# Gate weight work spread over the adapter's batches, the power formed by GpSimd, y on three PSUM banks

## The chip, the cores and the metric

The kernel runs on 1 core of one Trainium2 chip. The metric is device time in microseconds (us). Engines are called PE (TensorE), DVE (VectorE), ACT (ScalarE), POOL (GpSimd) and SP (SyncE, which here only issues transfers).

## The reference

For 16 sequences of 512 tokens and 512 channels: an adapter with a residual and a layer norm, then a gated FFN in which every operand is quantized, then another residual. The weights of the adapter are chosen per sequence by `ids`.

```python
Wd, Wu = down_w[ids], up_w[ids]                       # [16,512,128], [16,128,512]
z = relu(x @ Wd + bd)
y = x + z @ Wu + bu
h = (y - mean(y)) * rsqrt(var(y) + 1e-5) * g + b      # layer norm over 512 channels

h    = act_qdq(h)                                     # 16 bits, one scale for the whole tensor
up   = act_qdq(h @ dequant(w_up).T)                   # [16,512,1536]
gate = act_qdq(h @ dequant(w_gate).T)
gate = act_qdq(gate * u16(sigmoid(gate)))
out  = x + act_qdq(gate * up) @ dequant(w_down).T
```

`act_qdq` divides by max|x|/32767, rounds and multiplies back. `dequant` rounds a weight to 4 bits with one scale per block of 32 inputs.

## The kernel before

Each engine has a program of its own, written in order in one block per engine; semaphores join them. Nothing else sets an order: an engine does the next instruction of its block when its waits are met.

**The adapter** is the first stage, 228 us of 1752. It goes batch by batch, `b` = 0 to 15. For each batch:

- SP loads `xT` (x transposed, 1 MB, `load_xT`), the profile's down weight (256 KB, `load_wd`), its up weight and bias (`load_y`), x itself (1 MB, `load_x_in`) and a small tile of columns (`load_col`). `xin` has three buffers. Four batches of xT and three of the rest are asked for ahead.
- PE: `z_mm`, 4 matmuls of 128x512 in fp32, into one of two banks; `y_mm`, four tiles of tokens, each a bias matmul (L1125) and a product (L1126), into two banks in turn, so that tile t waits for the addition of tile t-2; `transposes`, 16 of 128x128, of the normalized batch.
- ACT: `relu` of z; `std`, the root of the variance (L512); `norm`, four activations (L519); `evac_h`, four that bring the transposed batch out of PSUM as `hT[b]` with gain and offset (L527).
- DVE: `stats`, four additions of x and y (L761), four BN_STATS (L765) and seven small operations on 128x4 that give the variance; `reduce_h`, the maximum of the batch before last (L804); `factors`, five small operations: a reciprocal, one Newton step for 1/sqrt and the shift.

PE's order is z(b+1), y(b), transposes(b-1). PE's `y_mm(b)` needs only z of its own batch, and so runs ahead of the norm by one batch.

**The gate weight** is prepared inside this stage. SP loads it in three parts of 128x2048 (`load_blocks(0, 0)`). On DVE, `block_maxima` (L696) reduces each part, for part 0 in batch 1 and for parts 1 and 2 in batch 2; `scales` follows in batch 2. A maximum over partitions in between (`all_max`) is POOL's. Then `part_quant` in batches 3, 4 and 5 quantizes a part and multiplies it back (L731, L733), `part_upper` on ACT makes its fp16 upper half (L490), `part_lower` on POOL the lower half (L461), PE transposes both (`part_transposes`, 32 of 128x128, in batches 6, 7 and 8), and ACT's `evac_part` (L496, four of 128x1024) puts them into `wg_hi` and `wg_lo`, before the transposes of the batch before. `part_at = {6: 0, 7: 1, 8: 2}` sets these batches.

**The rest**, from 228 us on: the gate product and the up product (each 2304 matmuls of 128x512, L1185 to L1187), and the down product (L1242 to L1244). Between the last transposes and the gate product PE runs 32 matmuls for no result (`keep_busy`, L1167).

## Time and profile before

| | us |
|---|---|
| median of 3 runs | 1754.86 (1752.58 to 1756.59) |
| the profiled execution | 1754.23 |
| its span, first to last instruction | 1752.4 |
| PE busy in the span | 1711.7 |
| DVE busy | 1143.8 |
| ACT busy | 718.9 |
| POOL busy | 41.4 |
| adapter stage (to the first gate matmul) | 228.5 |

PE sets the time of the products. The page's 40 slices, each 43.8 us, show PE under nine tenths only in the first four:

```profile
PE   7789899999999999999999999999999999999999
DVE  4877867965565545498888888888545345445543
PEclk9899999999999999999999999999999999999999
```

The digits are tenths of busy time, and for PEclk tenths of the full clock. The stage is read from the timeline (start, duration, engine, line, and in brackets how long the engine was idle before and what ended it), and from the chain of waits.

### The profile page before, as it was taken

The page shows a single profiled execution, that of the slowest core. Times are in us where ns is not written, and L with a number is a line of the kernel's source. Part 1 is how long each engine was busy: PE and PEld are TensorE (multiplying, and loading weights), DVE is VectorE, ACT ScalarE, POOL GpSimd, SP SyncE. Part 2 cuts the span into 40 slices and gives each one's busy share as a digit, 9 for nine tenths or more (in the row PEclk, how much of TensorE's full clock was granted, in tenths as well). Part 3 has the DMA queues.
Part 4 walks back from the last instruction along what each step waited for, and adds up shares of the span by engine and source line. Part 5 has one row for each costly group of instructions (what it writes and reads, how often), then busy time and mean ns, then how long its engine had stood idle before and what let it go on. Part 6 is the DMA issues. An engine that isn't in the chain of part 4 may idle for free.

```text
span 1752.4 us, 19874 instructions
## 1 busy us (share of the span) xinstructions
PE 1711.7 (98%) x7712; PEld 775.6 (44%) x7712; DVE 1143.8 (65%) x1063; ACT 718.9 (41%) x493; POOL 41.4 (2%) x25
## 2 busy tenths in 40 slices
PE   7789899999999999999999999999999999999999
PEld 2344344444444444444444444444444444444444
DVE  4877867965565545498888888888545345445543
ACT  3376611122222212388777787777212112112110
POOL 0020000001010000000000000000000000000000
PEclk9899999999999999999999999999999999999999
DMA  9557314465646222387777777777737546565652
GB/s 338 184 174 235 106 52 189 158 223 178 191 142 216 98 105 111 126 293 242 259 254 259 244 254 252 257 254 266 286 125 300 197 174 258 193 229 200 237 211 103
DMA packets 95349, 358.07 MB, mean 204 GB/s; under 512 B 10002, under 2 KB 18754, under 8 KB 69714
## 3 DMA queue, kind: packets, MB, share of 16 engines
q1 hardware_dynamic: 86818, 340.85, 55.3%
q10 hardware_dynamic: 8496, 16.78, 2.6%
q8 instruction: 19, 0.31, 0.1%
q14 instruction: 16, 0.13, 0.0%
HBM read 214.57 MB, written 143.02 MB: 204 GB/s over the span
## 4 chain that ended last, share of the span: by engine, by line
PE 86%; DVE 6%; DMA 4%; issue 2%; ACT 2%; SPq 0%; POOL 0%; POOLq 0%; ACTq 0%
PE psum L1185 19%; PE psum L1186 19%; PE psum L1187 19%; PE psum L1242 7%; PE psum L1244 7%; PE psum L1243 7%; DMA hmem<-up_scr 4%; PE psum L1126 3%; PE psum L1114 2%; PE psum L1134 1%; PE psum L1125 1%; DVE hmem L1062 1%; DVE arena L1050 1%; ACT arena L643 1%; DVE hmax L804 1%
## 5 line engine op out<-in xcount | busy, mean ns | idle before, releaser
L554 ACT ACTIVATE arena<-psum 128x2048 f32<-128x2048 f32 x95 | 178.1, 1875 | 412.5 <-PE psum L1187 412.5
L1185 PE MATMUL psum<-arena,hmem 128*128 128x512 f16 x768 | 291.1, 379 | 0.0
L1186 PE MATMUL psum<-arena,hmem 128*128 128x512 f16 x768 | 291.1, 379 | 0.0
L1187 PE MATMUL psum<-arena,hmem 128*128 128x512 f16 x768 | 291.1, 379 | 0.0
L1185 PE MATMUL psum<-arena,wg_hi 128*128 128x512 f16 x768 | 291.1, 379 | 0.0
L1186 PE MATMUL psum<-arena,wg_hi 128*128 128x512 f16 x768 | 291.1, 379 | 0.0
L1187 PE MATMUL psum<-arena,wg_lo 128*128 128x512 f16 x768 | 291.1, 379 | 0.0
L1242 PE MATMUL psum<-hmem 128*128 128x512 f16 x752 | 285.1, 379 | 2.8 <-DVE hmem L1055 2.8
L1243 PE MATMUL psum<-hmem 128*128 128x512 f16 x752 | 285.0, 379 | 0.0
L1244 PE MATMUL psum<-hmem 128*128 128x512 f16 x752 | 285.0, 379 | 0.0
L856 DVE TENSOR_REDUCE gmax<-arena 128x1 f32<-128x2048 f32 (+1 forms) x48 | 109.7, 2286 | 194.4 <-ACT arena L554 194.4
L643 ACT ACTIVATE arena<-hmem,K 128x2048 int16<-128x2048 f32 x24 | 48.0, 2002 | 312.1 <-DMA hmem<-up_scr 305.9
L1050 DVE SCALAR_TENSOR_TENSOR arena<-hmem,K,arena 128x2048 int16<-128x2048 int16 x47 | 110.4, 2349 | 89.3 <-ACT arena L643 87.7
L959 DVE TENSOR_REDUCE umax<-arena 128x2048 f32 (+1 forms) x47 | 107.4, 2286 | 60.6 <-ACT wg_hi L611 55.2
L1185 PEld LDWEIGHTS psum<-arena,wg_hi 128*128 128x128 f16 x768 | 75.1, 98 | 90.9 <-issue 0.5
L1187 PEld LDWEIGHTS psum<-arena,wg_lo 128*128 128x128 f16 x768 | 75.1, 98 | 90.7
L1185 PEld LDWEIGHTS psum<-arena,hmem 128*128 128x128 f16 x768 | 75.1, 98 | 90.7
L1186 PEld LDWEIGHTS psum<-arena,hmem 128*128 128x128 f16 x768 | 75.1, 98 | 90.6
L1187 PEld LDWEIGHTS psum<-arena,hmem 128*128 128x128 f16 x768 | 75.1, 98 | 90.6
L1186 PEld LDWEIGHTS psum<-arena,wg_hi 128*128 128x128 f16 x768 | 75.1, 98 | 90.5
L1242 PEld LDWEIGHTS psum<-hmem 128*128 128x128 f16 x752 | 73.6, 98 | 93.7 <-DVE hmem L1055 5.7
L1244 PEld LDWEIGHTS psum<-hmem 128*128 128x128 f16 x752 | 73.6, 98 | 88.9
(154 smaller groups left out, 1822.5 us busy)
## 6 DMA issues: line engine op xcount, KB each, us to landing
gate_scr<-arena SPq DMA_DIRECT2D x48, 1024.0 KB, 3.9
hmem<-gate_scr SPq DMA_DIRECT2D x48, 1024.0 KB, 7.6
up_scr<-arena SPq DMA_DIRECT2D x47, 1024.0 KB, 4.8
hmem<-g_scr SPq DMA_DIRECT2D x48, 512.0 KB, 4.8
hmem<-up_scr SPq DMA_DIRECT2D x24, 1024.0 KB, 6.6
arena<-up_scr SPq DMA_DIRECT2D x24, 1024.0 KB, 8.9
hmem<-xT_in SPq DMA_DIRECT2D x16, 1024.0 KB, 6.6
arena<-x_in SPq DMA_DIRECT2D x16, 1024.0 KB, 5.4
```

Source lines behind the costliest of these rows:

```text
L554: nc.scalar.activation(raw[m % 2], half1[m % 2], ACT.Copy).then_inc(done[m % 2], 1)
L643: nc.scalar.activation(uq[p], pin2[p], ACT.Identity, scale=k("cu")).then_inc(e_uq, 1)
L856: V.tensor_reduce(gmax[:, 0, bass.ds(n, 1)], raw[m % 2], AX.X, ALU.max, apply_absolute_value=True)
L959: V.tensor_reduce(umax[:, bass.ds(n, 1)], raw[h], AX.X, ALU.max, apply_absolute_value=True)
L1050: V.scalar_tensor_tensor(oq, gin2[p], k("cO"), uq[p], ALU.mult, ALU.mult).then_inc(e_oq, 1)
L1126: T.matmul(psum[:, py[t % 2], :], zsb[s][:, t * P:(t + 1) * P], wup[r], start=False, stop=True).then_inc(y_done, 1)
L1185: T.matmul(half[m % 2][:, o, :], hi, ah, start=(kt == 0), stop=False)
L1186: T.matmul(half[m % 2][:, o, :], hi, al, start=False, stop=False)
L1187: last = T.matmul(half[m % 2][:, o, :], lo, ah, start=False, stop=(kt == HK - 1))
L1242: T.matmul(half[u][:, t, :], ah, hi, start=first, stop=False)
L1243: T.matmul(half[u][:, t, :], ah, lo, start=False, stop=False)
L1244: last = T.matmul(half[u][:, t, :], al, hi, start=False, stop=end)
```

## The change

- The gate weight's work is spread: a block maximum in each of batches 0, 1 and 2; `scales` is cut in two, `scales_first` in batch 3 and `scales_second` in batch 4; the first multiplication of a part in batches 5, 6, 7 (`part_quant`), the second a batch later (`part_values`). Both are on DVE, as before. The integer part now goes into the free third of `wg_hi` or `wg_lo`. `part_at` becomes `{9: 0, 10: 1, 11: 2}`. `part_upper` stands behind relu instead of behind norm.
- 1/sqrt is one POOL instruction, `rstd`: ve to the power -0.5 on 128x4. ACT's root and four of DVE's five factor operations go; the variance takes five operations instead of seven. DVE's `shifts` is one operation.
- y has three banks in turn, z one. `xin` has four buffers; xT and the down weight are asked for three batches ahead, up weight and bias two. In the start, xT and the down weight of batch 2 stand ahead of `load_y(0)`; the three blocks stand between other loads.
- The down weight lies in memory so that each partition's row is 2 KB long.
- PE runs 12 matmuls for no result first, and waits for the identity only behind z of batches 0 and 1.

```diff
-        part_at = {6: 0, 7: 1, 8: 2}
+        part_at = {9: 0, 10: 1, 11: 2}
 
             load_x_in(0)
-            load_y(0)
             load_xT(2)
             load_wd(2)
+            load_y(0)
             load_col(1)
             load_y(1)
             load_x_in(1)
+            load_blocks(0, 0, [0])
             load_col(2)
-            load_xT(3)
-            load_wd(3)
             load_x_in(2)
-            load_y(2)
-            load_blocks(0, 0)
-            load_col(3)
+            load_blocks(0, 0, [1])
...
+            def rstd(b):
+                pool.wait_ge(var_ok, b + 1)
+                wait(pool, yn_ok, b - 1)
+                nc.gpsimd.tensor_tensor(rr[b % 2], ve[b % 2], nhalf, ALU.pow).then_inc(rstd_ok, 1)
...
-            all_max(smax_ok, 1, k("smax0"), k("sall0"), sall_ok)
-            for p in range(NG):
-                part_lower(p)
+            for b in range(B):
+                rstd(b)
+                if b + 2 in part_at:
+                    part_lower(part_at[b + 2])
+                if b == 3:
+                    all_max(smax_ok, 1, k("smax0"), k("sall0"), sall_ok)
...
-            std(0)
             norm(0)
             for b in range(1, B - 1):
                 relu(b + 1)
+                if b + 2 in part_at:
+                    part_upper(part_at[b + 2])
                 if b in part_at:
                     evac_part(part_at[b])
                 evac_h(b - 1)
-                std(b)
                 norm(b)
-                if b + 2 in part_at:
-                    part_upper(part_at[b + 2])
...
-                V.tensor_tensor(mu[s], bst[s][:, :, 1], bst[s][:, :, 4], ALU.add).then_inc(ag_done, 1)
...
-                V.tensor_scalar(ve[s], rs[s], LN_EPS, None, ALU.add).then_inc(var_ok, 1)
-
-            def factors(b):
...
+                V.scalar_tensor_tensor(ve[s], n2[s], 1.0 / H, sq[s], ALU.mult, ALU.add).then_inc(var_ok, 1)
+
+            def shifts(b):
 
                 s = b % 2
-                dve.wait_ge(std_ok, b + 1)
...
+                dve.wait_ge(rstd_ok, b + 1)
+                V.scalar_tensor_tensor(shift[s], mu[s], -0.5, rr[s], ALU.mult, ALU.mult).then_inc(shift_ok, 1)
...
                     reduce_h(b - 2)
-                factors(b)
-                for part in {1: (0,), 2: (1, 2)}.get(b, ()):
-                    block_maxima(0, 0, part)
-                if b == 2:
-                    scales(0, 0, 1, 3)
+                shifts(b)
+                if b < 3:
+                    block_maxima(0, 0, b)
+                if b == 3:
+                    scales_first(0, 0, 1, 3)
+                if b == 4:
+                    scales_second(0, 0, 1)
+                if b + 4 in part_at:
+                    part_quant(part_at[b + 4])
                 if b + 3 in part_at:
-                    if b + 3 == 6:
-                        dve.wait_ge(scales_ok, 1)
-                    part_quant(part_at[b + 3])
+                    part_values(part_at[b + 3])
...
-                    wait(pe, y_added, 4 * b + t - 1)
...
+                    wait(pe, y_added, 4 * b + t - 2)
+                    bank = py[(4 * b + t) % 3]
...
+            pe.wait_ge(filler_ok, 1)
+            for _ in range(12):
+                keep_busy(py[0], carve(hmem, 0, P, BF16), carve(hmem, 0, S, BF16))
             z_mm(0)
             z_mm(1)
+            pe.wait_ge(const_ok, 4)
             y_mm(0)
```

On POOL, from the identity to the work on the weight, the program before has these rows (an ISA row in front of a row of another kind loads that kind's library; L456 is the maximum over partitions, L461 the lower half):

```order
L452 CAST ident16<-ident 128x128 [waits const_ok]
L456 ISA
L456 ISA K<-K 128x1 [waits smax_ok]
L461 ISA
L461 TENSOR_TENSOR hmem<-hmem 128x2048 [waits prep_hi] x2
L461 TENSOR_TENSOR hmem<-hmem 128x2048 [waits part_tr,prep_hi]
```

and the changed one these, L472 being the power:

```order
L472 TENSOR_TENSOR arena<-arena 128x4 [waits yn_ok,var_ok] x2
L456 ISA
L456 ISA K<-K 128x1 [waits smax_ok]
L472 ISA
L472 TENSOR_TENSOR arena<-arena 128x4 [waits yn_ok,var_ok] x4
L461 TENSOR_TENSOR hmem<-hmem 128x2048 [waits prep_hi]
```

Both loads and the maximum now stand between the power of batch 3 and that of batch 4.

On DVE, before, the end of batch 4 (L804 the maximum of h, L792 to L800 the factors, L731 and L733 the multiplications) and the first additions of batch 5:

```order
L804 TENSOR_REDUCE hmax<-hmem 128x1
L792 RECIPROCAL arena<-arena 128x4
L794 SCALAR_TENSOR_TENSOR arena<-arena 128x4
L796 TENSOR_TENSOR arena<-arena 128x4
L798 SCALAR_TENSOR_TENSOR arena<-arena 128x4
L800 SCALAR_TENSOR_TENSOR arena<-arena 128x4
L731 TENSOR_TENSOR hmem<-hmem 128x2048
L733 TENSOR_TENSOR hmem<-hmem 128x2048
L761 TENSOR_TENSOR arena<-psum,arena 128x512 x2
```

In the changed program, the end of batch 6 and the first additions of batch 7 (L801 the shift, L733 the first multiplication of part 1, L742 the second of part 0):

```order
L805 TENSOR_REDUCE hmax<-hmem 128x1
L801 SCALAR_TENSOR_TENSOR arena<-arena 128x4
L733 TENSOR_TENSOR wg_lo<-hmem,arena 128x4x512
L742 TENSOR_TENSOR hmem<-wg_hi,arena 128x2048
L773 TENSOR_TENSOR arena<-psum,arena 128x512 x2
```

Batches 6 and 7 have two multiplications, as batches 3 to 5 had; batches 5 and 8 have one.

On ACT the changed program has, from relu of batch 10 on (L518 relu, L500 upper half of part 2, L506 evacuation of part 0, L533 evacuation of h, L525 norm):

```order
L518 ACTIVATE hmem<-psum,arena 128x512
L500 ACTIVATE hmem<-hmem 128x2048
L506 ACTIVATE wg_hi<-psum 128x2x512 x2
L506 ACTIVATE wg_lo<-psum 128x2x512 x2
L533 ACTIVATE hmem<-psum,arena 128x512 x4
L525 ACTIVATE arena<-arena 128x512 x4
```

The root is gone from each batch, and the upper half has come from behind norm to behind relu.

## Rows read from the trace of the kernel before

**Rows 1.** The page, part 1: busy time and share of the span per engine.

```profile
PE 1711.7 (98%) x7712; PEld 775.6 (44%) x7712; DVE 1143.8 (65%) x1063; ACT 718.9 (41%) x493; POOL 41.4 (2%) x25
```

**Rows 2.** The chain of waits in order of time: start, duration, what.

```profile
160.11 1.75 PE psum L1134 x16
228.54 0.38 PE psum L1185
```

**Rows 3.** The timeline of PE: first y matmul of batches 0, 3 and 9.

```profile
19.35 0.39 PE L1125 MATMUL psum<-arena,ones 3*128 3x512 bf16 x1
...
49.63 0.38 PE L1125 MATMUL psum<-arena,ones 3*128 3x512 bf16 x1
...
143.88 0.39 PE L1125 MATMUL psum<-arena,ones 3*128 3x512 bf16 x1
```

**Rows 4.** The timeline of DVE in batch 2, and of PE's first y there.

```profile
38.95 0.39 PE L1125 MATMUL psum<-arena,ones 3*128 3x512 bf16 x1
...
45.16 1.27 DVE L765 BATCH_NORM_STATS2 arena<-arena 128x6 f32<-128x512 f32 x2
...
47.21 2.28 DVE L804 TENSOR_REDUCE hmax<-hmem 128x1 f32<-128x2048 f32 x1
...
50.28 4.47 DVE L696 TENSOR_REDUCE hmem<-hmem 128x64 f32<-128x2048 f32 x2
```

**Rows 5.** Windows over DVE's scales: length, DVE busy, granted clock, DMA share, GB/s.

```profile
54.76:56.87 2.11, 1.91 (x7) 0.54 0.71 237
56.87:59.25 2.38, 2.21 (x8) 0.50 0.03 9
```

**Rows 6.** Groups by line, adapter stage: DVE's first multiplication (busy, mean ns, idle before).

```profile
L731 DVE TENSOR_TENSOR hmem<-hmem 128x2048 int16<-128x2048 f32 x3 | 6.9, 2284 | 0.0
```

**Rows 7.** The timeline of POOL, and the library loads of line 466 (first, last start).

```profile
9.96 0.28 POOL L449 TENSOR_SCALAR_AFFINE_SELECT ident<-ident 128x128 f32<-128x128 f32 x1 [8.89 <-issue]
...
57.04 0.38 POOL L456 PARTITION_ALL_REDUCE K<-K  x1 [46.45 <-DVE K L710]
91.98 4.07 POOL L461 TENSOR_TENSOR hmem<-hmem 128x2048 f16<-128x2048 f32 x1 [34.55 <-ACT hmem L490]
...
373.42 3.09 POOL L466 TENSOR_TENSOR hmem<-hmem 128x1536 f32 x1 [30.93 <-issue]
...
L466 POOLq MODIFY_POOL_CONFIG  x16: 11/11/11, 366.6 to 584.1; - x16
```

**Rows 8.** The timeline of ACT and PE: norm of batch 5, transposes behind it.

```profile
103.23 2.93 ACT L519 ACTIVATE arena<-arena 128x512 f32<-128x512 f32 x4 [1.94 <-DVE arena L800]
...
112.23 1.97 PE L1134 MATMUL psum<-ident,arena 128*128 128x128 f32 x16 [1.03 <-ACT wg_lo L496]
```

**Rows 9.** PE after a stand, and windows: length, engines' busy time, granted clock, DMA.

```profile
76.12 0.60 PE L1125 MATMUL psum<-arena,ones 3*128 3x512 bf16 x1 [3.00 <-DVE arena L761]
...
76.00:78.00 2.00, 1.88 (x3) 0.60 (x3) 1.27 (x3) 0.00 (x0) 0.00 (x0) 0.50 0.59 193
82.00:84.00 2.00, 2.00 (x15) 1.76 (x14) 1.93 (x11) 1.83 (x3) 0.00 (x0) 0.94 0.00 0
```

**Rows 10.** The start: PE; two issues of SP, each with its time to landing.

```profile
10.65 8.77 PE L1114 MATMUL psum<-hmem,arena 128*128 128x512 f32 x16 [10.65 <-POOL ident L452]
...
2.90 0.42 SPq L245 DMA_DIRECT2D arena<-down_w  x1
DMA to landing us min/median/max: 4.9/4.9/4.9
...
6.60 0.43 SPq L259 DMA_DIRECT2D arena<-x_in  x1
DMA to landing us min/median/max: 7.6/7.6/7.6
```

**Rows 11.** The end of the stage, DVE: additions of batch 15, last half norm.

```profile
208.58 1.29 DVE L761 TENSOR_TENSOR arena<-psum,arena 128x512 f32<-128x512 f32 x2
...
216.21 1.00 DVE L825 TENSOR_SCALAR arena<-arena 128x512 f32<-128x512 f32 x2
```

183 lines of the change are left out of this document (90 added, 93 removed).

## The prediction

> **What bounds the kernel now.** I read the page first. TensorE (PE) is busy 98% of the span [rows 1], so only a place where PE stands or runs slowly can give time back. The chain of waits, in order of time, shows where. It is PE throughout from 228.54 us on, where the gate product starts, apart from short pieces that no edit touches. Before that, in the adapter, it is PE in the first three batches and in batches 9 to 14, as at 160.11 [rows 2]; one batch takes 10.67 us there, as from 38.95 to 49.63 [rows 3, 4]. Between these it names VectorE (DVE) for five batches and ScalarE (ACT) for two. The y product of batch 0 starts at 19.35, that of batch 3 at 49.63, that of batch 9 at 143.88 [rows 3]. Six batches took 94.25 us where six periods of PE would take 64.0. This is the stage in which the gate weight is prepared, and nearly all that the change can win lies in it. In the timeline of batch 2 DVE goes from the last statistics straight into the maximum, the factors and two block maxima [rows 4], then into the scales (2.1 and 2.4 us) [rows 5]. PE starts y of batch 3, has no bank for its third tile and stands until DVE is through.
>
> I give times inside the stage as t, in us after the y product of batch 3 starts. Without a stall, batch b starts y at t = 10.67 (b - 3).
>
> **The middle.** PE's own work does not change there: 3 x 1.8 us of weight transposes stay, now in batches 9 to 11. The most that can go is 94.25 - 64.0 - 5.4 = 24.9 us. What comes back as new stalls is found engine by engine.
>
> DVE. One batch is four additions and four BN_STATS. Back to back they follow at 0.64 us (two take 1.27 or 1.29) [rows 4, 11], so 5.1 us. The seven small operations took 0.77 us (46.43 to 47.21) [rows 4]; five should take 0.65. The maximum takes 2.2. The five factor operations end about 0.9 us after it [rows 4]; one shift instead is 0.2. Sum 8.2 us against 10.67, so 2.5 us to spare per batch; before it was about 1.7. The added work of the weight is the same as before: scales 2.1 + 2.4, nine multiplications or maxima of 2.28 [rows 5, 6]. Batches 0 to 2 get a block maximum each, covered by the spare (batches 0 and 1 have no maximum of h). Batch 3 gets 2.1, batch 4 2.3, batch 5 2.3, batches 6 and 7 4.6, batch 8 2.3.
>
> With three y banks PE can run three tiles ahead, so DVE's first addition of a batch may end 4.1 us after y starts (three tiles of 1.37). When PE sets the pace, statistics are complete 8.1 us after y starts (38.95 to 47.21 is 8.26, less the two operations).
>
> POOL. Here I find a new wait. The cross-partition maximum now stands between the powers of batches 3 and 4, and the order of instructions puts a library load before and behind it. In the trace the load before AFFINE_SELECT makes it start 8.9 us late, and the load at 366.6 lets the subtraction start at 373.42, 6.8 us later, though its input was ready. The load behind the first maximum was free, since its subtraction ran only at 91.98, at once after its input [rows 7]. So a load runs when it is issued and costs 6.8 to 8.9 us. I take 6.8, a load while the kernel runs. Power 3 ends at t = 8.4; load to 15.3; maximum 0.38 to 15.7; load to 22.5; power 4 to 22.8; shift 4 ends at 23.05. DVE would have reached it at 21.0 (statistics at 18.8, maximum 2.2). DVE and all behind it (the second part of the scales, the additions of batch 5, which PE's banks wait for) lose 1.9 us.
>
> The Trainium skill (GPSIMD Engine Reference, Instruction dispatch) puts the first call after a freshly loaded kernel at about 6 us, with no visible instruction. By its figure the shift of batch 4 would wait for nothing, and the time would be 1.4 us below mine. The trace's 6.8 is longer and decides.
>
> The power itself, 128x4, is in no row. Below it is bounded by nothing faster than ACT's root and DVE's reciprocal, which it replaces: 0.1 us. Above, by the longest elementwise operation of POOL, 4.07 us for 128x2048 [rows 7]. I take 0.3, near the small end, as it has four columns. Up to 2.1 us is hidden under the maximum of h from batch 2 on. At 4.07, DVE's batch becomes 10.1 us and the time 1747.
>
> The recurrence, with these numbers:
> - Batch 5: scales to t = 25.35, first addition to 26.05, while tile 3 wants 25.45: PE stands 0.7 with the semaphore. Statistics at 31.1, maximum and shift 33.5, one multiplication 35.75.
> - Batch 6: y starts 32.7, first addition done 36.4, tile 3 at 36.8, no stall. Statistics 41.5, shift 43.9, two multiplications 48.4.
> - Batch 7: y starts 43.4, tile 3 wants 47.5, gets 49.1: 1.6. Then 54.15, 56.55, 61.05.
> - Batch 8: y starts 55.7, tile 3 wants 59.8, gets 61.75: 1.95.
> Together 4.3 us. From batch 9 on DVE has its spare back.
>
> ACT. Batch 9 now has norm, relu, the upper half of part 2 and the evacuation of part 0 in one batch. The same sequence stood from 103.23 to 112.23 before, 9.0 us, and the last transposes waited 1.03 for it [rows 8]. Norm of batch 8 can start at t = 69.3, so the transposes start at 78.3 to 78.5, while y of batch 9 ends at 75.6: 2.9 us. Batches 10 and 11 lack the upper half (1.89 us) and come in time.
>
> The clock. After PE stood 3.00 us, y at 76.12 ran at the low level, 1.2 GHz, and stayed there for some six us [rows 9]. After 1.03 us it did not fall [rows 8]. A stand of 2.9 is nearly the first case: six us at half speed, 3.0 us more. The three low stretches of the old middle are inside the 24.9.
>
> **The start.** PE now waits neither for the identity nor at low clock: z of 0 and 1 took 8.77 us from 10.65 [rows 10], of which some 1.7 was low clock. With the filler and without POOL's load it can start at 7.8, when its weight lands, and ends by 15. But y of batch 0 now queues behind xT of batch 2 and its weight. x of batch 0, issued at 6.60, landed 7.6 us later, 14.2. Since the weight landed at 7.8, 2.25 MB came (xT and weight of batch 1, x of batch 0), 2.84 us per MB [rows 10]. 1 MB, 0.25 and 0.25 more is 18.4 for up_w; the bias, a few KB, comes with it. So y of batch 0 starts at 18.4, not 19.35: 0.95 won. PE has stood 3.4 us before it, and by the same reading the clock is low again: 2.8 us lost in y 0. Net +1.85. The table load that goes (1.28) lay in idle time of ACT.
>
> **The end.** y of batch 15 found its third bank full until 208.58; the first half of the last normalisation ran at 216.21 [rows 11]. With the third bank and shorter factors, the additions start 0.7 earlier, the stall of 2.0 between them goes and the run of additions ends 1.0 earlier; four DVE operations and ACT's root less, a power more, is 0.5. Together 1.5. The filler of 32 matmuls behind the last transposes and the split of h end at the same moment, so both move along. From 228.54 on nothing changes. Its POOL load for the maximum of h now starts only after the last power, 6.8 us in the 8 to 9 available.
>
> **Sum.** +1.85 - 24.9 + 4.3 + 2.9 + 3.0 - 1.5 = -14.35. Against the profiled execution, 1754.23 (span 1752.4 and 1.8 around it), this is 1739.9. It stands 0.6 below the median of the runs, 1754.86; I forecast 1740.
>
> **Rivals.**
> - No low clock: both gaps (3.4 and 2.9) are shorter than the one that certainly lowered it, or are filled better. 5.8 us less: 1734. For it, PE has filler just before; against it, the 3.00 in the trace. 0.20.
> - The library loads take 8.9 as at the start. Shift 4 ends at 26.9, PE stands 4.4 instead of 0.7 and the clock falls: 3.7 + 3.0, 1747. Against it: the load at 366.6. 0.17.
> - The other side: the power is slow. From batch 2 on DVE's cycle is 6.05 + p, and with 25 us of weight work 15 cycles are 185.1 us, as now, at p = 4.6. From there each us costs 15. At p = 6 it is 20.6 us slower, 1775. It speaks for it that a power is a longer program than the subtraction of the row; against it, that it has 512 times fewer columns. 0.08.
> - The change only moves the bound: transfers at the start come late (x and xT of batches 1 to 3 share the queue with the three blocks, now in between), or ACT keeps each batch over 12 us. About 12 us of the gain goes, 1752. Against it: 2.5 MB per batch take 7.1 us of 10.67, and in three of four periods ACT has none of the weight's work. 0.07.
> - My forecast, 1740: 0.48.
>
> A measurement of this kernel tells about 0.2%, 3.5 us, from no change. Faster by more than that is 0.88 (the forecast, the first two rivals and part of the fourth), within it 0.04, slower 0.08. The range is 1730 to 1751: from the first rival with its errors to the second and the upper bound of the power. The forecast's own is 1735 to 1745.
>
> **What will show it.** Y of batch 0 near 18.4 and its matmuls at 1.2 GHz. POOL: the power's duration, and 14 us from power 3 to power 4. PE standing before the fourth tile in batches 5, 7, 8, and before the transposes in batch 9 for ACT. Y of batch 9 near t = 70 and the gate product near 214. A period over 10.7 us in plain batches, or a power over 2 us, would make the prediction wrong; a middle without any POOL gap would make it too high.

## The result, and the profile of the changed kernel

The changed kernel takes 1748.97 us (median of 8 runs, 1747.47 to 1752.35). The kernel before took 1754.59 us beside it (8 runs, 1752.58 to 1756.59). The ratio is 0.9971 with a 95% interval of 0.9961 to 0.9982, a gain of 5.6 us. The forecast was 14.35 us. So the sign is as forecast, the time lies inside the range of 1730 to 1751, and it lies outside the forecast's own range of 1735 to 1745. The gain is less than half of the one forecast.

The profiled execution of the changed kernel took 1751.12 us (span 1749.3). Part 1 of its page, which answers to [rows 1]:

```profile
PE 1711.6 (98%) x7724; PEld 777.4 (44%) x7724; DVE 1136.7 (65%) x968; ACT 716.9 (41%) x476; POOL 57.5 (3%) x42
```

The busy shares hardly move, so they say nothing about where the time went. The starts of y do. These rows of PE's timeline are the first y matmuls of batches 0, 3, 6, 9 and 15 and the first matmul of the gate product. (Below, y(b) is the first y matmul of batch b, z(b) the first of its z.)

```profile
18.63 0.37 PE L1130 MATMUL psum<-arena,ones 3*128 3x512 bf16 x1 [1.29 <-issue]
...
48.89 0.39 PE L1130 MATMUL psum<-arena,ones 3*128 3x512 bf16 x1
...
91.44 0.39 PE L1130 MATMUL psum<-arena,ones 3*128 3x512 bf16 x1
...
131.77 0.38 PE L1130 MATMUL psum<-arena,ones 3*128 3x512 bf16 x1
...
202.19 0.39 PE L1130 MATMUL psum<-arena,ones 3*128 3x512 bf16 x1
...
224.36 0.38 PE L1193 MATMUL psum<-arena,wg_hi 128*128 128x512 f16 x1 [0.21 <-DVE arena L855]
```

Before, y of batches 0, 3 and 9 started at 19.35, 49.63 and 143.88 [rows 3], and the gate product at 228.54 [rows 2]. The gate product now starts 4.2 us earlier. Behind it nothing is edited, and that part took 1524.9 us here (1749.3 less 224.36) and 1523.9 before. The experiments below have 1521 to 1525 for it, so this part moves by up to 3.5 us from one execution to another without an edit. That is why I read each effect from the starts of y and the whole from the medians. A trace is one execution, though, and the starts of y move too (experiment 3).

Four waits hold what is missing. The first fence is PE's timeline in batches 5, 8 and 9, the second windows of 4 us in batches 5 and 9 (length, busy time of PE, PEld, DVE, ACT and POOL, granted clock, DMA share, GB/s):

```profile
82.31 0.60 PE L1130 MATMUL psum<-arena,ones 3*128 3x512 bf16 x1 [7.88 <-DVE arena L773]
...
121.81 0.60 PE L1130 MATMUL psum<-arena,ones 3*128 3x512 bf16 x1 [4.19 <-DVE arena L773]
...
141.12 3.67 PE L1139 MATMUL psum<-ident,arena 128*128 128x128 f32 x16 [3.79 <-ACT wg_lo L506]
```

```profile
80.00:84.00 4.00, 1.69 (x3) 0.74 (x4) 3.83 (x11) 2.81 (x5) 0.00 (x0) 0.50 0.01 2
...
140.00:144.00 4.00, 2.88 (x14) 2.89 (x15) 4.00 (x2) 2.64 (x5) 4.00 (x2) 0.50 0.82 318
```

The fourth wait is 0.57 us in batch 7. Each of the three longer ones is followed by matmuls at half the clock (0.60 us for a matmul that takes 0.39 at full clock, and 0.50 of the clock in the windows). With that, batch 5 took 10.5 us too long, batch 7 0.6, batch 8 5.9 and batch 9 6.2. The sum is 23.3 us before rounding, of a ceiling of 24.9 that the change could have won in the middle.

What stands ahead of the first of them is on POOL. Its timeline from power 3 on:

```profile
57.07 1.01 POOL L472 TENSOR_TENSOR arena<-arena 128x4 f32<-128x4 f32 x1 [9.66 <-DVE arena L795]
66.15 0.38 POOL L456 PARTITION_ALL_REDUCE K<-K  x1 [8.07 <-issue]
78.03 1.05 POOL L472 TENSOR_TENSOR arena<-arena 128x4 f32<-128x4 f32 x1 [11.50 <-issue]
...
112.67 4.06 POOL L461 TENSOR_TENSOR hmem<-hmem 128x2048 f16<-128x2048 f32 x1
```

"issue" means that POOL waited for nothing that the trace shows: these are the two library loads, 8.07 and 11.50 us. And on DVE the shift of batch 4, which waits for that power, and the shifts of batches 7 and 8:

```profile
79.11 0.16 DVE L801 SCALAR_TENSOR_TENSOR arena<-arena 128x4 f32<-128x4 f32 x1 [9.25 <-POOL arena L472]
...
113.72 3.02 DVE L801 SCALAR_TENSOR_TENSOR arena<-arena 128x4 f32<-128x4 f32 x1
...
129.07 3.03 DVE L801 SCALAR_TENSOR_TENSOR arena<-arena 128x4 f32<-128x4 f32 x1
```

These rows show two different things. The first row is 9.25 us of idle time with a releaser. The other two have no idle time at all, but an instruction of four columns takes 3.02 us instead of 0.16. Line 461 on POOL started at 112.67 and ended at 116.73, and the shift ended at 116.74. A list of waits would not show this stall, only the duration of the instruction does.

So there were two theories. "Loads": the library loads around the first maximum cost about 10 us. "Port": POOL's subtraction of two SBUF tiles, which now runs directly behind the power, holds up DVE's shift, as if both needed one port to SBUF. The rival to both was that DVE's own load, over 12 us in batches with weight work, sets the middle anyway, so that taking away a wait only uncovers the next.

### The profile page after: what moved, and what is told of

It reads as the page before. It is cut to its first block, busy times and chain, and to the rows that moved or that the text cites. A ratio compares the mean times of both kernels' runs of the same rounds, so it can differ in the third digit from the quotient of the medians.

```text
span 1749.3 us, 19827 instructions
## 1 busy us (share of the span) xinstructions
PE 1711.6 (98%) x7724; PEld 777.4 (44%) x7724; DVE 1136.7 (65%) x968; ACT 716.9 (41%) x476; POOL 57.5 (3%) x42
## 4 chain that ended last, share of the span: by engine, by line
PE 83%; DVE 7%; DMA 5%; issue 3%; ACT 2%; SPq 0%; POOL 0%; POOLq 0%; ACTq 0%; DVEq 0%
PE psum L1194 19%; PE psum L1193 19%; PE psum L1195 19%; PE psum L1250 7%; PE psum L1252 7%; PE psum L1251 7%; DMA hmem<-up_scr 4%; PE psum L1131 3%; PE psum L1118 2%; PE psum L1139 1%; DVE arena L1054 1%; DVE hmem L1066 1%; ACT arena L645 1%; PE psum L1130 1%; DVE hmax L805 1%
```

## The experiments

Every kernel was timed beside the kernel before. "Changed" is the changed kernel, 1748.97 us.

**1. The maximum left out (e1_copy_max).**

```diff
                 if b == 3:
-                    all_max(smax_ok, 1, k("smax0"), k("sall0"), sall_ok)
+                    pool.wait_ge(smax_ok, 1)
+                    nc.gpsimd.tensor_copy(k("sall0"), k("smax0")).then_inc(sall_ok, 1)
```

> The changed kernel, but the maximum of the gate scales over the partitions is left out: GpSimd copies each partition's own value instead, which needs no code load, so GpSimd makes neither the load ahead of the all-reduce (8.07 us) nor the one ahead of power 5 (11.50 us). Left out of the computation: the common factor of the gate weight over the partitions. Theory 'loads': the shift of batch 5 no longer stands 9.25 us, TensorE's 7.88 us idle behind y of batch 5 and the 2.65 us of low clock go, y(6) starts 10.7 us after y(5) instead of 21.2, and the program ends 8 to 10.5 us earlier: 1739 to 1741 us. Rival 'VectorE bounds the middle': with the loads gone the adds of batches 5 and 6 are late in any case, y(6) still starts 15 us or more after y(5), and the program gains less than 3 us: 1746 to 1749 us.

Measured: 1742.05 us (4 runs, 1738.67 to 1742.72), ratio to before 0.9932 (0.9915 to 0.9948). POOL's and PE's timelines, the copy, the next power, and y of batch 6:

```profile
61.70 0.19 POOL L482 COPY K<-K 128x1 f32<-128x1 f32 x1 [3.28 <-DVE K L713]
68.10 1.01 POOL L472 TENSOR_TENSOR arena<-arena 128x4 f32<-128x4 f32 x1 [6.21 <-DVE arena L796]
...
81.26 0.39 PE L1131 MATMUL psum<-arena,ones 3*128 3x512 bf16 x1
```

(The expectation counts from one: its "power 5" and "shift of batch 5" are those of batch 4 in the text.) The power of batch 4 starts when DVE's variance is there. Y of batch 6 starts at 81.26 instead of 91.44 and y of batch 15 at 192.61 instead of 202.19: 10.2 and 9.6 us. The stalls of batches 8 and 9 stay (4.19 and 3.21 us). By the median the gain is 6.9 us, less than the 8 to 10.5 expected, while the profiled execution, 12.4 us shorter in span, shows more; y of batch 15 lies between them. Of the four traces with these loads and three y banks, the changed kernel's has the longest stall in batch 5: from y(5) to y(6) it took 21.20 us, and 19.68, 19.99 and 19.84 in experiments 3, 2 and 6. So the loads cost 9.0 to 10.5 us in batch 5, which is what theory "loads" says, and DVE's load does not bound batches 5 and 6.

**2. Zeros for the lower half (e3_lower_half_memset).**

```diff
-                nc.gpsimd.tensor_tensor(part_lo[p % 2], nat[0][p], part_hi[p % 2], ALU.subtract).then_inc(prep_lo, 1)
+                nc.gpsimd.memset(part_lo[p % 2], 0.0).then_inc(prep_lo, 1)
```

> The changed kernel, but GpSimd writes zeros for the lower half of the gate weight (an instruction without an SBUF input) instead of the subtraction of two SBUF tiles (4.06 us, three times). Left out of the computation: the lower half of the gate weight. Theory 'the subtraction blocks the shift': the shifts of batches 7, 8 and 9, 3.02 to 3.04 us in the changed kernel, take 0.16 us; the stall of 4.19 us behind y of batch 8 shrinks to under 1.5 us, the wait for ScalarE of 3.79 us in batch 9 shrinks too, and with the low clock behind them the program gains 5 to 9 us: 1740 to 1744 us. Rival 'the 3 us are something else' (the power's result that comes late, ScalarE's copy of the upper half): the shifts keep their 3 us and the time stays within 1 us of the changed kernel. Rival 'ScalarE bounds batch 9': the shifts are short, but TensorE still waits over 3 us for the evacuation of the weight, and the gain is 2 to 4 us.

Measured: 1742.54 us (4 runs, 1740.94 to 1743.78), ratio 0.9932 (0.9916 to 0.9949). POOL's, DVE's and PE's timelines:

```profile
111.70 1.80 POOL L461 MEMSET hmem<- 128x2048 f16 x1
...
112.78 0.15 DVE L801 SCALAR_TENSOR_TENSOR arena<-arena 128x4 f32<-128x4 f32 x1
...
118.00 0.38 PE L1130 MATMUL psum<-arena,ones 3*128 3x512 bf16 x1 [1.32 <-DVE arena L773]
...
134.03 3.35 PE L1139 MATMUL psum<-ident,arena 128*128 128x128 f32 x16 [2.13 <-ACT wg_lo L506]
```

The shift runs in the middle of the memset and takes 0.15 us. So it is not POOL being busy that holds DVE up. The stall of batch 8 falls from 4.19 to 1.32 us, and the matmul behind it keeps full clock (0.38). In batch 9 ScalarE still keeps PE waiting 2.13 us. ACT's norm of batch 8, which waits for the shift, starts the sequence that PE waits for; here it is in the changed kernel and in this one:

```profile
132.13 2.93 ACT L525 ACTIVATE arena<-arena 128x512 f32<-128x512 f32 x4 [4.04 <-DVE arena L801]
...
125.03 2.93 ACT L525 ACTIVATE arena<-arena 128x512 f32<-128x512 f32 x4 [2.33 <-DVE arena L801]
```

From there to PE's transposes it is 9.0 us in both (to 141.12 and to 134.03), so ScalarE's work did not change, only its start. Counted from y(8), PE's transposes start after 27.7 us with the subtraction and after 21.5 without. Gain 6.4 us: theory "port", with 2.1 us and the low clock behind it left for ScalarE's own order.

**3. The start's transfers in the old order (e2_bias_first).**

```diff
             load_x_in(0)
+            load_y(0)
             load_xT(2)
             load_wd(2)
-            load_y(0)
```

> The changed kernel with one part of the new start order undone: the load of y's weights for batch 0, with its wait for the bias, stands ahead of the third x and z weights again, as in the kernel before. Theory 'the new order gives nothing and costs nothing': y(0) starts at 18.6 us, since ScalarE's relu releases it and not the bias, y(1) at 27 to 28, and the time is within 1 us of the changed kernel (1748 to 1750 us). Rival 'the third x is what the order buys': z(2) and y(1) start up to 2 us later and the time rises by 1 to 2 us.

Measured: 1750.5 us (9 runs, 1747.83 to 1751.1), ratio 0.9973 (0.9963 to 0.9983). Y of batch 0 starts at 19.00, y of batch 1 at 27.93. The median is 1.5 us above that of the changed kernel, but the ratios to the kernel before, 0.9973 and 0.9971, do not differ. The new order of transfers alone is worth nothing that I can measure.

This trace also shows two things about single executions, since its middle is that of the changed kernel. Its stalls differ: 7.32 us in batch 5 and 2.62 in batch 9, where the changed kernel had 7.88 and 3.79, and from y(0) to y(15) it took 181.5 us against 183.6. And its clock fell in the start. These are PE's rows of z(1), in the changed kernel and here:

```profile
13.66 3.67 PE L1118 MATMUL psum<-hmem,arena 128*128 128x512 f32 x8 [2.21 <-ACT hmem L518]
...
13.70 5.37 PE L1118 MATMUL psum<-hmem,arena 128*128 128x512 f32 x8 [2.21 <-ACT hmem L518]
```

The same stand of 2.21 us is followed by z at full clock in the changed kernel's trace and by z at the low one here (granted clock 0.50 from 14 to 16 us). Over the eight traces with one z bank and z(1) behind the relu, z(1) ran at the full clock in three (the changed kernel, experiments 5 and 11) and at the low one for some us in five (1, 2, 3, 6 and 7).

**4. The price of a load (e4_load_price, e5_power_price).** To the kernel before, unused work is added at the end of POOL's weight work (in the second kernel also behind the gate's all-reduce): an addition or a power of 128x4 on a scratch tile and all-reduces of 128x1 in turn. The loop of the first:

```diff
+                    for make in (lambda: nc.gpsimd.tensor_tensor(ident_spare, ident_spare2, ident_spare2, ALU.add),
+                                 lambda: nc.gpsimd.partition_all_reduce(ar_out, ar_in, P, RMAX)):
+                        make().then_inc(probe, 1)
```

> The kernel before, to which unused work of GpSimd is added in its idle time: twice an addition of 128x4 followed by an all-reduce, on a scratch tile, while loads for the batches still run (from about batch 10 on), and once more when the last batches' loads have ended (from about 200 us). Each change between the two kinds of instruction should bring a code load. Theory 'the price depends on what else the DMA queues do': loads of 8 to 11.5 us while batches are loaded and 6.8 to 8.3 us behind them. Rival 'the price depends on which code is loaded': the addition's load costs about 11 us and the all-reduce's about 8 us at both places. Rival 'neither': all within 1 us of each other. The time of the whole stays that of the kernel before within 1 us if the last switch ends ahead of the maximum of h, and rises by up to 20 us if not.

> The kernel before, to which unused work of GpSimd on a scratch tile is added: behind the all-reduce of the gate scales a power, an all-reduce and an addition (128x4 each, or 128x1), and behind the last lower half once more max, power, max, add, power, max, add, max. It settles why the load ahead of power 5 took 11.50 us where the loads of an all-reduce and of an addition took 5.9 to 8.3 us. Theory 'the place': the first load, issued at about 59 us with the batches' transfers, takes over 9 us whatever the code, and power and addition cost the same behind the last lower half (6 to 8.3 us). Theory 'the code': the load ahead of a power takes 10.5 to 11.5 us at both places, the one ahead of an addition about 7 us. Rival 'neither, it scatters': loads of the same kind at neighbouring places differ by over 2 us.

Four rows of POOL's timeline in the second: behind the gate's all-reduce a power and then a maximum, and later a power and a maximum again. The number in brackets is the load.

```profile
64.64 1.05 POOL L473 TENSOR_TENSOR arena<-arena 128x4 f32<-128x4 f32 x1 [6.74 <-issue]
71.64 2.17 POOL L475 PARTITION_ALL_REDUCE arena<-arena  x1 [5.94 <-issue]
...
140.63 1.05 POOL L473 TENSOR_TENSOR arena<-arena 128x4 f32<-128x4 f32 x1 [7.97 <-issue]
...
166.23 0.38 POOL L475 PARTITION_ALL_REDUCE arena<-arena  x1 [8.81 <-issue]
```

In both kernels together (1757.14 and 1752.83 us, one run each beside 1754.3) there are 14 such loads, of 5.89 to 8.81 us. Ahead of a power they are 6.74 and 7.97, ahead of an addition 6.82 to 8.72, ahead of a maximum 5.89 to 8.81. So it is not the code that is loaded, and the place at about 59 us isn't dear either (6.74). The share of the DMA engines during the load does not sort them: it was 0.00 for one of 6.74 us, 0.38 for 5.89, 0.92 for 6.28 and 0.62 for 8.27. Of the expectations, "it scatters" is what remains. But the load ahead of power 4 in the changed kernel is not explained by this. It took 11.50 us there, and 11.02, 10.48, 10.97 and 10.97 in the four experiments that keep it (2, 3, 6 and 8), longer than any of the 14, with a DMA share of 0.63 to 0.67 during it, like others that were short. What makes it so stays open.

The Trainium skill (GPSIMD Engine Reference, Instruction dispatch) measures 5.95 us for the first call behind a load. The shortest loads here, 5.89 us, agree with it; the two that matter took 8.07 and 11.50, and the trace decides.

**5. The maximum by DMA (e6_max_by_dma).** The 128 values go to memory and come back to every partition; VectorE reduces them.

```diff
+                if b == 3:
+                    sp.wait_ge(smax_ok, 1)
+                    sp.dma_start(m_scr.rearrange("a p -> p a"), k("smax0")).then_inc(max_in, 16)
+                    sp.wait_ge(max_in, 16)
+                    sp.dma_start(max_all, m_scr.partition_broadcast(P).rearrange("r a n -> r (a n)")).then_inc(max_in, 16)
...
-                if b == 3:
-                    all_max(smax_ok, 1, k("smax0"), k("sall0"), sall_ok)
...
+                if group == 0:
+                    dve.wait_ge(max_in, 32)
+                    V.tensor_reduce(k("sall0"), max_all, AX.X, ALU.max).then_inc(sall_ok, 1)
                 dve.wait_ge(sall_ok, group + 1)
```

> The changed kernel, complete in its computation, with the maximum of the gate scales over the partitions taken off GpSimd: SyncE stores the 128 values to memory, reads them back to every partition, and VectorE reduces them (one more reduction of 128x128). GpSimd makes no code load between batch 0 and the maximum of h. Theory 'loads': the transfers end by about 67 us, ahead of VectorE's use in batch 4 (about 70 us), the stall of 7.9 us in batch 5 and its low clock are gone as where the maximum was left out (1742 us), and the time is 1740 to 1744 us. Rival 'the round trip is late': VectorE waits for it in batch 4 ahead of the adds of batch 5, by 2 us or more, and y(6) starts over 12 us after y(5): 1744 to 1748 us.

Measured: 1742.0 us (4 runs, 1739.76 to 1743.41), ratio 0.9928 (0.9907 to 0.995). DVE's and PE's timelines:

```profile
74.53 0.29 DVE L725 TENSOR_REDUCE K<-arena 128x1 f32<-128x128 f32 x1 [2.95 <-DMA arena<-m_scr]
...
76.60 0.60 PE L1138 MATMUL psum<-arena,ones 3*128 3x512 bf16 x1 [1.78 <-DVE arena L781]
```

The time is as theory "loads" says, and the rival's wait is there too. The store of 512 bytes, issued at 61.70, landed 7.5 us later, and the read back, issued at 69.20, 5.2 us after its own issue. The megabytes of the batches explain less than 2.5 us of the store and nothing of the read's first 2.8 us: the DMA share was 1.06 up to 63 us, 0.37 to 64 us and 0.00 from there to 72 us. How much is the price of any small transfer here, and how much that the store writes 128 separate values, no run shows. Y(5) to y(6) took 14.13 us: 10.5 us too long became 3.5.

**6. The subtraction moved, not removed (e7_lower_over_adds).**

```diff
                 if b + 2 in part_at:
+                    pool.wait_ge(y_added, 4 * (b + 1) + 1)
                     part_lower(part_at[b + 2])
```

> The changed kernel, complete in its computation, with one more wait on GpSimd: the subtraction for the lower half of the gate weight starts when the first add of the next batch is done, so that it runs beside VectorE's adds from PSUM and its statistics instead of beside the shift. It separates the place of the subtraction from its being there at all. Theory 'the subtraction blocks an operation of VectorE with two SBUF inputs and leaves adds from PSUM alone': the three shifts take 0.16 us, the adds and statistics keep 0.6 to 0.7 us each, and the time is that of the kernel with zeros in its place (1742.5 us) within 1.5 us. Rival 'it slows whatever VectorE does from SBUF': the adds and statistics beside it grow by 2 us or more in sum and the time stays at 1746 to 1750 us.

Measured: 1740.83 us (4 runs, 1740.08 to 1745.14), ratio 0.9931 (0.9907 to 0.9954). POOL's and DVE's timelines around the first subtraction:

```profile
117.86 4.10 POOL L461 TENSOR_TENSOR hmem<-hmem 128x2048 f16<-128x2048 f32 x1 [6.26 <-DVE arena L774]
...
118.30 0.68 DVE L778 BATCH_NORM_STATS2 arena<-arena 128x6 f32<-128x512 f32 x1
118.90 0.67 DVE L774 TENSOR_TENSOR arena<-psum,arena 128x512 f32<-128x512 f32 x1
...
124.68 0.15 DVE L802 SCALAR_TENSOR_TENSOR arena<-arena 128x4 f32<-128x4 f32 x1
```

The same subtraction takes its 4.1 us beside DVE's statistics (one SBUF input) and adds (PSUM and SBUF), and these keep 0.68 and 0.67 us. One wait on one semaphore gives 8.1 us. It settles theory "port": of the operations of DVE met here, the one with two SBUF inputs collides. That is also why the kernel before was spared, where the subtraction started when ScalarE's half was ready [rows 7] and ran beside other work.

The Trainium skill (SBUF — State Buffer, "SBUF: two separate sides") says that whichever of the two starts first, a VectorE operation with two SBUF inputs or a GpSimd operation that reads SBUF, gets the shared ports for the whole instruction and the other blocks. The traces agree: the shift ends with the subtraction (3.02 us instead of 0.16), and the memset and the adds from PSUM collide with nothing.

**7. Both causes together (e11_two_causes).** Experiments 5 and 6 in one kernel.

> Complete in its computation: the changed kernel with the maximum by DMA and the subtraction beside the adds, nothing else. It asks whether the two causes add up. Alone they gave 7.0 and 8.1 us by their medians. Theory 'they are independent': y(15) starts 13 to 15 us before that of the changed kernel (202.2 us), at 187 to 189 us, and the time is 1733 to 1736 us. Rival 'a common floor': VectorE's own load in batches 6 to 8 (12.1 us a batch) takes part of it back, so that they give 9 us or less together: 1739 to 1742 us.

Measured: 1735.26 us (4 runs, 1734.17 to 1738.61), ratio 0.9897 (0.9878 to 0.9915). That is 13.7 us below the changed kernel; the two alone gave 7.0 and 8.1. Y of batch 15 starts at 187.56. They are independent, to 1.4 us. (Y(0) itself came at 20.59 in this trace, 2.0 us late, since z(0) and z(1) both ran partly at the low clock.)

**8. Two banks for y and two for z (e10_two_y_banks).** One part of the change undone.

```diff
-        pz, py, ptr = 0, [1, 2, 3], 4
+        pz, py, ptr = [0, 1], [2, 3], 4
```

> The changed kernel, complete in its computation, with one part undone: y on two banks and z on two banks, as in the kernel before. Theory 'the third bank hides VectorE's delays': y tile t then waits for the add of tile t-2 and not t-3, so each batch whose adds begin late (batches 5 to 8) stalls up to 1.4 us more, the start is 1 to 2 us earlier since z(1) doesn't wait for the relu of batch 0, and the time is 1751 to 1757 us. Rival 'the third bank is worth nothing': the stalls of batches 5 to 9 are the same to 0.5 us, y(0) starts at 16.4 to 17.5 us, and the time is 1746 to 1749 us.

Measured: 1757.21 us (10 runs, 1753.28 to 1760.94), ratio 1.0013 (1.0001 to 1.0025). PE's timeline at y of batch 0 and in batch 5, then the window of batch 0 (columns as above), and last the window of batch 0 in the changed kernel:

```profile
18.31 0.37 PE L1130 MATMUL psum<-arena,ones 3*128 3x512 bf16 x1 [3.10 <-issue]
...
83.47 0.60 PE L1130 MATMUL psum<-arena,ones 3*128 3x512 bf16 x1 [8.45 <-DVE arena L773]
```

```profile
18.31:28.81 10.50, 10.50 (x21) 3.26 (x21) 5.71 (x13) 0.69 (x1) 0.67 (x1) 0.84 1.03 402
```

```profile
18.63:27.54 8.91, 8.91 (x20) 3.05 (x20) 5.71 (x13) 0.69 (x1) 0.66 (x1) 1.00 1.05 406
```

The third y bank, taken from z, is worth 8.2 us here: without it the change would not be faster than before. Batch 5 takes 22.7 us instead of 21.2, batch 7 14.3 instead of 11.3, batches 8 and 9 together 37.8 instead of 37.0, and the start costs 2.3 us more; y of batch 15 starts at 209.40, 7.2 us later. The start shows something beside. With two z banks z of batch 1 does not wait, PE stands 3.10 us ahead of y of batch 0, and batch 0 runs at 0.84 of the clock and takes 10.50 us instead of 8.91. With one z bank the idle time is cut in two, 2.21 us ahead of z(1) and 1.29 ahead of y(0), and in the changed kernel's trace the clock stays full. In the five traces named in experiment 3 it falls in z(1) instead. In four of them the slower z fills the idle time ahead of y(0), and y(0) starts at 18.9 to 19.0, only 0.3 to 0.4 us later. This experiment changes both banks at once, so it does not part the y bank from the z bank; of the 7.2 us, 2.0 are there at y(3), ahead of the middle.

**9. All edits (e8_all).** Experiments 5 and 6, and three more:

```diff
+                if b in part_at:
+                    evac_part(part_at[b])
                 relu(b + 1)
                 if b + 2 in part_at:
                     part_upper(part_at[b + 2])
-                if b in part_at:
-                    evac_part(part_at[b])
...
-                if b >= 2:
+                if b in (6, 7):
+                    part_quant(part_at[b + 4])
+                elif b >= 2:
                     reduce_h(b - 2)
                 shifts(b)
+                if b in (9, 10):
+                    reduce_h(b - 5)
...
+            act.wait_ge(const_ok, 2)
+            nc.scalar.activation(carve(arena, 48448, 4, F32)[0:PARTS, :], ones[:, 0:4], ACT.Relu)
...
-            relu(1)
+            relu(1, ptr)
...
-            z_mm(1)
+            z_mm(1, ptr)
```

> Complete in its computation: the maximum by DMA and the subtraction beside the adds as in the two kernels above, and three more edits. ScalarE evacuates the weight's transposes ahead of the relu and the upper half in batches 9 to 11 (in the changed kernel TensorE waits 3.79 us for it in batch 9). VectorE's reductions of h in batches 6 and 7 move to batches 9 and 10, with the int16 weight product in their place ahead of the shift. At the start the first z of batch 1 goes to an idle bank, and an unused relu on ScalarE brings the table load ahead of z(0). Theory 'sum of the parts': y(0) starts 1.3 to 2.2 us earlier, every stall from batch 5 to batch 9 is under 0.6 us, y(15) starts at 178 to 182 us instead of 202.2, and the time is 1726 to 1732 us. Rival 'the weight product holds up the power': GpSimd's power has two SBUF inputs, so it waits for the end of the product of 2.28 us in batches 6 and 7, the shift comes 3.5 us behind the statistics instead of 2.4, and the time is 1730 to 1736 us. Rival 'the gain is given back': with the batches faster, loads or ScalarE come late in batches 9 to 13 and the time is above 1736 us.

Measured: 1728.86 us (4 runs, 1728.16 to 1734.6), ratio 0.9865 (0.9839 to 0.9891). POOL's power in batch 6, PE's y of batch 0, and the window behind it:

```profile
91.85 2.99 POOL L479 TENSOR_TENSOR arena<-arena 128x4 f32<-128x4 f32 x1 [8.92 <-DVE arena L806]
...
18.09 0.37 PE L1145 MATMUL psum<-arena,ones 3*128 3x512 bf16 x1 [3.10 <-issue]
```

```profile
20.00:24.00 4.00, 4.00 (x8) 1.08 (x7) 2.08 (x4) 0.00 (x0) 0.00 (x0) 0.75 1.03 405
```

The only stand of PE between y of batch 1 and the last batch is 1.63 us in batch 5. The second rival is seen and costs nothing: DVE's multiplication of 2.28 us, two SBUF inputs, holds POOL's power up in turn (2.99 us instead of 1.01), but DVE has room in that batch. The start is a small loss: y of batch 0 starts only at 18.09. Of what it needs, the z and its relu are early, so it must be its own transfers that it waits for, though the trace names no releaser; with these transfers earlier (experiment 10) it starts at 16.48. The clock then falls as in experiment 8: y(1) at 28.60 instead of 27.54.

**10. The maximum used one batch later, the bias first (e9_best).**

```diff
-                if b in (6, 7):
+                if b in (5, 6, 7):
                     part_quant(part_at[b + 4])
...
                 if b == 4:
-                    scales_second(0, 0, 1)
+                    scales_inverse(0)
+                if b == 5:
+                    scales_second(0, 0, 1)
...
+            load_y(0)
             load_x_in(0)
             load_xT(2)
             load_wd(2)
-            load_y(0)
```

> Complete in its computation: the kernel with all edits (1728.9 us), with two more. VectorE uses the maximum in batch 5 instead of batch 4, since the round trip took until 75.0 us there and held VectorE 2.80 us and TensorE 1.63 us; its reduction of h in batch 5 moves to batch 9 to make room. At the start the load of y's weights stands ahead of the x of the add and the third x of z: y(0) waited 3.10 us there, at 18.09 us, and a low clock of 0.82 and 0.75 of full speed followed. Theory 'both stalls go': y(5) to y(6) takes 10.7 us, y(0) starts at 15.5 to 16.5 us with at most 1.5 us of idle TensorE ahead and full clock behind, y(1) by 26 us, and the time is 1723 to 1727 us. Rival 'the start is bound by the transfers': the third x for z(2) or the add's x comes late instead, y(1) starts at 27.5 us or later, and the gain is that of batch 5 alone: 1726 to 1728 us.

Measured: 1728.42 us (5 runs, 1726.28 to 1729.23), ratio 0.985 (0.9835 to 0.9864). Y(5) to y(6) takes 11.03 us and PE's timeline has no wait there, so the stall of batch 5 is gone. Y of batch 1 starts at 25.48, 3.1 us earlier, and all of it and more is given back by z of batch 3:

```profile
35.50 5.12 PE L1136 MATMUL psum<-hmem,arena 128*128 128x512 f32 x8 [2.57 <-DMA hmem<-xT_in]
```

Y(1) to y(2) takes 15.08 us. The start is bound by transfers, in a later batch than the rival said.

**11. The same with the start of the changed kernel (e12_best).**

> Complete in its computation: the kernel above (1728.4 us) with the start of the changed kernel put back as it was: no early table load, z of batch 1 on the one z bank behind the relu of batch 0, and the old order of the first transfers. It keeps the maximum by DMA used in batch 5, the subtraction beside the adds, ScalarE's order and the moved reductions. Theory 'the start is bound by transfers': the earlier y(0) (16.48 us) was paid back in z of batch 3, which waited 2.57 us for its x and met a low clock (y(1) to y(2) took 15.08 us), so the old start has y(3) at 48.9 to 49.3 us instead of 51.23, y(15) at 179 to 180 us, and the time is 1725 to 1727.5 us. Rival 'the starts are worth the same': a transfer that comes late in the old start too, y(3) at 50 us or later, and the time is within 1 us of 1728.4 us.

Measured: 1725.63 us (5 runs, 1724.93 to 1729.57), ratio 0.9836 (0.9822 to 0.9849). That is 30.0 us below the kernel before in the same runs and 23.3 below the changed kernel. PE's timeline, y of batch 15 and the gate product, and the first 200 us as windows; the last two rows are the same windows of the kernel before:

```profile
178.93 0.39 PE L1146 MATMUL psum<-arena,ones 3*128 3x512 bf16 x1
...
201.10 0.38 PE L1209 MATMUL psum<-arena,wg_hi 128*128 128x512 f16 x1 [0.43 <-DVE arena L870]
```

```profile
0.00:100.00 100.00, 93.87 (x295) 40.27 (x296) 73.19 (x141) 48.06 (x67) 12.25 (x17) 1.00 0.82 298
100.00:200.00 100.00, 96.07 (x420) 47.83 (x419) 84.60 (x140) 68.98 (x92) 23.69 (x13) 0.98 0.45 157
```

```profile
0.00:100.00 100.00, 76.26 (x209) 32.56 (x210) 68.50 (x143) 36.65 (x54) 5.55 (x10) 0.88 0.71 245
100.00:200.00 100.00, 97.49 (x401) 45.69 (x399) 79.13 (x178) 68.79 (x100) 8.14 (x2) 1.00 0.62 209
```

Y of batch 3 starts at 48.57, so the transfers of this start come in time and the rival is out. Batches 2 to 13 now take 10.67 us, 12.46 with the weight's transposes and 11.0 in batch 5: the ceiling of the change in the middle, reached to 0.4 us. From y(14) to y(15), where no z stands between, it is 7.24 us, as before.

## Why the prediction was wrong

The two columns are us added to the time. "Measured" is read from the starts of y and of the gate product in the changed kernel's trace, which is one execution. The trace of experiment 3, with the same middle, has 16.7 and 4.5 in the third and fourth row.

| Step | Forecast | Measured | How it is read |
|---|---|---|---|
| Start, up to y of batch 3 | +1.85 | -0.74 | 48.89 against 49.63 |
| Ceiling of the middle | -24.9 | -24.9 | in batches without a stall 10.67, or 12.46 with transposes |
| Stalls of batches 5 to 8 with their low clock | +4.3 | +17.1 | 82.88 us from y(3) to y(9), less 64.0 and one 1.8 |
| Batch 9: wait for ScalarE and low clock | +5.9 | +6.2 | 18.69 less 12.46 |
| End | -1.5 | -1.9 | y(15) to the gate product: 22.17 us, before 24.05 |
| Sum | -14.35 | -4.2 | |

- **Step "POOL", the duration of the library loads, failed.** I took 6.8 us for each, from one load at 366.6 us, though the other row I had said 8.9. They took 8.07 and 11.50. From power 3 to power 4 it was to be 14 us and was 20.96 (57.07 to 78.03). The wait was found, with the right instruction, engine and chain; the two loads together were 6.0 us longer than the 13.6 of the sum, and the powers of batches 3 and 4 added 0.7 us each. Since the first 1.2 us of delay were covered and the rest was not, 0.7 us of stall became 7.88. Behind it came 2.65 us of low clock, which the step did not have at all. That is the mechanism of the second rival ("the library loads take 8.9", 0.17), which gave 4.4 + 3.0. Experiments 1 and 5 show it: without the loads y(6) starts 10.2 and 6.7 us earlier. Why the second load is so long is not known.
- **Step "DVE", the recurrence for batches 6 to 8, failed by an omission.** It priced the shift at 0.2 us in every batch. The subtraction on POOL was costed nowhere, since it had been free before. The diff puts it directly behind the power, and the shift also starts directly behind the power, so that they meet each time. It cost 2.9 us of DVE in batches 7, 8 and 9. No rival held this. Experiments 2 and 6 show it. What the recurrence gave for DVE's own load (1.6 + 1.95 us in batches 7 and 8) was right as a mechanism and somewhat large: 0.57 and 1.32 us with the collision gone.
- **Step "The start", the low clock, failed.** Y of batch 0 came at 18.63 (forecast 18.4). But I had PE stand 3.4 us in one piece before it. I overlooked that with one z bank z of batch 1 waits for the relu of batch 0. That cuts the idle time in two (2.21 and 1.29 us). In the changed kernel's trace the clock did not fall; that part is luck, as in five traces with the same stand of 2.21 us it fell in z(1). There it cost little: y(3) started at 49.15 to 49.27 in four of them, still ahead of the 49.63 before, and at 50.86 in the fifth. What the step priced, y of batch 0 at the low clock, happened in none of the eight. Experiments 8 and 9 put the single piece back (3.10 us) and it does happen, though it costs 1.6 us and not 2.8. The 1.7 us of low clock that I read into the start of the kernel before are not in its granted clock either, which is 1.00 there; z(0) and z(1) took 8.77 us together where two z at full clock take 7.2, for a reason that is not shown.
- **Batch 9 came out as forecast, for partly another reason.** ScalarE's sequence took 9.0 us, as the step said. But it started late, behind the late shift of batch 8, and PE came late too, behind its stall in batch 8. The wait that was left was 3.79 us, forecast 2.9, and the low clock about 2.4, forecast 3.0; in experiments 1, 3 and 5 the wait was 3.21, 2.62 and 2.62. Without the collision it was 2.13 (experiments 2 and 6). So the agreement of 6.2 with 5.9 is in part chance: 4.5 to 6.3 us came out in these four traces.
- **The power** took 1.01 us, forecast 0.3. (The lower bound of 0.1 was too low as well: the root that it replaces takes 0.21 in the trace before.) It stays hidden under DVE's maximum of 2.28 us, as the step said, except in batch 4, where it stands behind the load, and the third rival (slow from 4.6 us on) is out.
- **The end** was right, 1.9 instead of 1.5. POOL stood 8.34 us ahead of the maximum of h until DVE's result came, so the load there was hidden, in the 8 to 9 us of cover that the step had. How long it took can't be read from a wait that DVE ended.
- The first rival (no low clock at either gap) is out, as the clock fell in batch 9. It held for the start in this trace, but not by its reason: the forecast gap of 3.4 us is longer, and not shorter, than the 3.00 us of [rows 9]. The fourth (transfers or ScalarE bind every batch) is out: the batches without a stall take 10.67 us.

## What to carry to other kernels

When an operation moves to a shared or rarely used engine, list everything that engine does, with its operands and the moment it will now start, not only the operation moved. Two SBUF inputs on VectorE against a GpSimd operation that reads SBUF is a wait that shows only as a long duration, and one wait that shifts the GpSimd operation beside adds from PSUM removes it (8.1 us here). Work that needs another library should not stand between two uses of the same engine in a periodic loop, as it costs two loads (19.6 us of POOL's time here). Where two rows give two sizes for a load and the cover ends between them, make the sum with the larger one too. And where one execution shows the clock falling or not falling behind a short stand, look at a second one before it goes into a sum.

## What the runs showed of the hardware

- A library load of GpSimd took 5.89 to 8.81 us in 14 idle places of two kernels and 10.48 to 11.50 us at one place in five kernels. Neither the code loaded nor the share of the DMA engines sorts them.
- A power of 128x4 on GpSimd takes 1.01 us, an addition of the same size 0.19.
- The collision works both ways: a shift of 0.16 us took 3.02 behind POOL's subtraction, and a power of 1.01 us took 2.99 behind DVE's multiplication. A memset on POOL, and adds from PSUM or statistics on DVE, met the other engine's work without a delay.
- The clock fell behind short stands, but not always. Behind a stand of 3.10 us it fell in both traces that have one at y(0). Behind the same 2.21 us ahead of z(1) it fell in five of eight. Behind 1.78 us in batch 5 (experiment 5) it fell to 0.50, behind 1.63 us there (experiment 9) and 1.32 us in batch 8 (experiment 2) it stayed at 1.00.
- A store of 512 bytes took 7.5 us to land and a read of 64 KB 5.2 us, with a DMA share of 0.00 during most of the first and half of the second.
